# A sequential memory scan: both groups' chains woven on VectorE, products by parts, near sums over written slots

**Profile.** The page is one execution under the profiler, slowest core; times in us unless marked ns, Lnnn a source line. Parts: engine busy times, 40 slices in busy tenths (PEclk is TensorE's granted clock), DMA queues, the critical chain, the costliest instruction groups (busy, mean ns, idle before and its releaser), DMA issues. The chain is left out here.

```text
span 4448.7 us, 109537 instructions
## 1 busy us (share of the span) xinstructions
PE 3744.6 (84%) x44268; PEld 3132.7 (70%) x44268; DVE 2504.3 (56%) x8138; ACT 549.9 (12%) x1173; POOL 740.6 (17%) x1900
## 2 busy tenths in 40 slices
PE   6999999999999999697656566687998878859587
PEld 5898988769989887454424455687997778857444
DVE  4454545145455452223756888888787887852413
ACT  0101011310010112211211110101001000001011
POOL 1000000000000000000002434334343332332021
PEclk9999999999999999777855555555555555556589
DMA  1010000000000000100003110111000000021111
GB/s 37 16 17 2 16 2 16 2 6 16 2 16 16 2 1 2 25 0 4 0 10 91 32 35 29 31 29 31 26 25 32 22 29 24 22 75 46 21 39 27
DMA packets 189736, 96.97 MB, mean 22 GB/s; under 512 B 139463, under 2 KB 172535, under 8 KB 188632
## 3 DMA queue, kind: packets, MB, share of 16 engines
q1 hardware_dynamic: 183574, 84.19, 8.1%
q10 hardware_dynamic: 4626, 7.39, 0.4%
q0 software_dynamic: 1280, 2.10, 0.2%
HBM read 76.11 MB, written 15.96 MB: 21 GB/s over the span
## 5 line engine op out<-in xcount | busy, mean ns | idle before, releaser
L349 PEld LDWEIGHTS im_acc<-im_cwt,im_chan 128*128 128x128 f32 x2048 | 268.7, 191 | 123.0 <-issue 117.3
L468 ACT ACTIVATE im_a<-im_acc 128x512 f32<-128x512 f32 x256 | 152.9, 597 | 1376.7 <-PE im_acc L349 1376.7
L204 POOL DMA_DIRECT2D image_rows<-im_ho x16 | 9.6, 603 | 1761.2 <-DVEq L459 1761.2
L445 DVE COPY im_chan<-im_ring 128x512 f32<-128x512 f32 x192 | 132.8, 692 | 286.8 <-PE im_ring L296 286.8
L346 PE MATMUL im_acc<-im_u,im_e 97*128 97x512 f32 x512 | 265.3, 599 | 7.6 <-DVE im_u L439 7.6
L349 PE MATMUL im_acc<-im_cwt,im_chan 128*128 x2048 | 270.1, 274 | 0.0
L258 PE MATMUL im_ring<-im_d,im_a 128*128 128x128 f32 (+1 forms) x2048 | 242.5, 281 | 19.1 <-issue 12.9
L258 PEld LDWEIGHTS im_ring<-im_d,im_a 128*128 128x128 f32 x2048 | 239.5, 198 | 22.1 <-issue 18.5
L1641 PE MATMUL sc_ps<-H,sc_cols 128*128 128x128 f32 x768 | 231.2, 457 | 11.9 <-POOL H L1528 11.5
L439 DVE COPY im_u<-im_ring 80x512 f32<-80x512 f32 x256 | 171.6, 685 | 118.8 <-PE im_ring L290 118.8
L406 DVE COPY im_half_t<-im_ring 128x480 f32<-128x480 f32 x192 | 168.5, 903 | 116.5 <-PE im_ring L258 116.5
(11 more groups left out here) (394 smaller groups left out, 7460.3 us busy)
## 6 DMA issues: line engine op xcount, KB each, us to landing
sc_g_row<-mem_g_rows_dram SPq DMA_DIRECT2D x96, 256.0 KB, 3.5
im_wbd<-in_c_mix_dram SPq DMA_DIRECT2D x32, 400.0 KB, 6.1
sc_w_row<-mem_w_rows_dram SPq DMA_DIRECT2D x192, 64.0 KB, 2.5
sw_g_all<-sw_gates SPq DMA_DIRECT2D x8, 768.0 KB
mem_hist_h_dram<-sc_hist_h ACTq DMA_DIRECT2D x6, 512.0 KB, 3.0
mem_hist_dz_dram<-sc_hist_dz ACTq DMA_DIRECT2D x6, 512.0 KB, 3.7
mo_hist_dz<-mem_hist_dz_dram SPq DMA_DIRECT2D x8, 384.0 KB, 6.4
mo_hist_h<-mem_hist_h_dram SPq DMA_DIRECT2D x8, 384.0 KB, 6.5
```

Of the source, the lines that this page charges most:

```text
L349: mm = MM(acc[:, p % 2, m:512:4], chan[:, p % 2, m * 128:(m + 1) * 128], cwt[:, bass.ds(l, 1), :].rearrange("p a c -> p (a c)"), start=Fal ...
L468: nc.scalar.activation(a[:, g, :, :].rearrange("p c (w x) -> p (c w) x", x=32)[:, :, p * 4:p * 4 + 4], acc[:, p % 2, :].rearrange("p (c m) ...
```

**Timings so far.**

- time, median of 3 runs: 4446.72 us (4445.55 to 4456.87)
- span of the profiled execution: 4448.7 us
- first and last sigmoid of the scan begin at: 2402.2 and 3951.7 us
- TensorE busy, of the span: 3744.6 us (84%)
- VectorE busy: 2504.3 us (56%)
- GpSimd busy: 740.6 us (17%)
- ScalarE busy: 549.9 us (12%)

**Reference program.**

```python
def _mlp(params, z):
    W0, W1, P0, P1 = params
    h = z @ W0 + z @ P0
    h = jax.nn.silu(h)
    return h @ W1 + h @ P1
...
def loss_fn(params, kk, vv):
    pred = _mlp(params, kk)
    return jnp.mean((pred - vv) ** 2)

def step(carry, xs):
    cp, cm = carry
    k_t, v_t, q_t, a_t, th_t, e_t = xs
    g = jax.vmap(jax.grad(loss_fn))(cp, k_t, v_t)
    s = lambda c: c[:, :, None]
    nm = jax.tree_util.tree_map(lambda m, gg: m * s(e_t) - s(th_t) * gg, cm, g)
    np_ = jax.tree_util.tree_map(lambda p, m: p * (1.0 - s(a_t)) + m, cp, nm)
    out_t = jax.vmap(_mlp, in_axes=(0, 0))(np_, q_t)
    new_carry = jax.lax.stop_gradient((np_, nm))
    return (new_carry, out_t)
```

**Change tried.** The two groups' operations alternate one by one on VectorE, and each waits for a counter of the value that it needs. The factor 2/64 moves into constants and into values made at the stage's start, so that operations with a scalar become plain ones. TensorE begins with a value's first bf16 part and takes each further part as it appears; the form that sums several parts in one product is used in all chunks, not in the last two alone, with one reduction more on VectorE in chunks 1 to 3. The near sums run over the slots written so far, rounded up to 4, which makes five loop bodies of each chunk's one on TensorE. ScalarE stores dy and makes a second sigmoid; GpSimd forms slope and slope times weight. The hidden path takes one product with the weighted slope in place of two with the slope and the weight, and the clearing of the histories goes away. The core of the diff (the new semaphores and counting functions, the same operations for other values, and the order in chunk 0 are left out):

```diff
--- before.py
+++ after.py
                         elif what == 2:
-                            ins = V.tensor_copy(M["v_y"][:, g * G:(g + 1) * G, :].rearrange("p b t -> p (b t)"), src)
+                            ins = V.tensor_scalar(M["v_y"][:, g * G:(g + 1) * G, :].rearrange("p b t -> p (b t)"), src, 2.0 / DM, None, ALU.mult)
...
     GW = QB * NC
-    APART = 4
     with ExitStack() as ctx:
...
+                    def gradients_before(g):
+                        if i and not last:
+                            pool.wait_ge(dz_ready, count(t - 1, g))
+                            if g == 0:
+                                pool.wait_ge(g_rows_in[k], (t + 1) // 2 * 16 + (16 if k else -16 * c))
+                            P.tensor_tensor(four(z_prod[:, g, :, :], i), upto(hist_dz, g, c, i), over(g_row[:, k, 2 * GW * g:2 * GW * (g + 1)], i), ALU.mult).then_inc(zprod_ready, 1)
...
+                    def activations(g):
+                        if i:
+                            now = h_now[:, g, 0, :].rearrange("p (a c b) -> p a c b", a=2, c=2).unsqueeze(4)
+                            pool.wait_ge(h_stored, count(t - 1, g))
+                            pool.wait_ge(h_ready, count(t, g))
+                            for a in range(2):
+                                ins = P.tensor_tensor(four(prod[:, g, :, :], i)[:, a], upto(hist_h, g, c, i)[:, a], bc(now[:, a], 128, 2, QB, i), ALU.mult)
+                            made["halves", g] = s.mark(ins)
...
+                    def weighted_slope(g):
+                        if not last:
+                            if i == 0 and g == 0:
+                                pool.wait_ge(g_rows_in[k], (t + 1) // 2 * 16 + (16 if k else -16 * c))
+                            pool.wait_ge(slope_ready, count(t, g))
+                            weight = g_row[:, k, 2 * GW * g:2 * GW * (g + 1)].rearrange("p (b s) -> p b s", s=NC)[:, :, i:i + 1].rearrange("p (c b) s -> p c (b s)", c=2)
+                            P.tensor_tensor(quads(slope_g[:, g, :]), quads(slope[:, g, :]), bc(weight.unsqueeze(1), 128, 2, 2, QB), ALU.mult).then_inc(slope_g_ready, 1)
...
+                    gradients_before(0)
+                    activations(0)
+                    add_halves(0)
+                    activations(1)
+                    add_halves(1)
+                    slope_part(0)
+                    gradients_before(1)
+                    slopes(0)
+                    slope_part(1)
+                    weighted_slope(0)
+                    slopes(1)
+                    weighted_slope(1)
+                    output_weights(0)
+                    past_weights(0)
+                    past_weights(1)
+                    output_weights(1)
...
+                            def gates(g):
+                                act.wait_ge(z_ready, count(t, g))
                                 A(sg[:, g, :], z[:, g, :], ACT.Sigmoid).then_inc(sg_ready, 1)
-                                act.wait_ge(h_ready, 2 * (c * NC + 2 * i + k) + g + 1)
+                                A(not_sg[:, g, :], z[:, g, :], ACT.Sigmoid, scale=-1.0).then_inc(sg_ready, 1)
+
+                            def store_h(g):
+                                act.wait_ge(h_ready, count(t, g))
                                 A(h_at(hist_h, g, c, 2 * i + k), quads(h_now[:, g, 0, :]), ACT.Copy).then_inc(h_stored, 1)
+
+                            def store_y(g):
+                                for b2 in range(2):
+                                    act.wait_ge(dy_made, 2 * count(t, g) - 1 + b2)
+                                    A(y_at(halves[b2], g, c, 2 * i + k), dy_now[halves[b2], g, 0, own_cols[b2]], ACT.Copy).then_inc(y_stored, 1)
+
+                            gates(0)
+                            gates(1)
+                            store_h(0)
+                            store_h(1)
+                            store_y(0)
...
+                    def step_products(i, n_max):
...
+                        def output_scores(g, m):
+                            for cc in range(c):
                                 for b2 in range(2):
                                     for a in range(2):
...
+                                        MM(score_h3(g)[:, 0:m + 1, cc, own_cols[b2]], h_f[:, cc, 2 - m, a, (2 * b2 + g) * GW:(2 * b2 + g + 1) * GW],
+                                           top(h_now[:, g, 0:m + 1, (2 * a + b2) * QB:(2 * a + b2 + 1) * QB]), start=False, stop=True, skip_group_check=True)
...
+                        def forward_scores(g):
+                            pe.wait_ge(h_ready, count(t, g))
+                            first_output(g, 0, True)
+                            output_scores(g, 0)
+                            pe.wait_ge(rest_made, forward(t, g))
+                            first_output(g, 1, False)
+                            output_scores(g, 1)
+                            pe.wait_ge(parts_made, forward(t, g))
+                            output_scores(g, 2)
+                            first_output(g, 2, False).then_inc(scores_done, 1)
+
...
+                        def activation_sums(g):
+                            if n_max:
+                                pe.wait_ge(prod_ready, near_count(c, i, g))
...
+                                    mm = MM(part(hh(g), n_max), cols[:, b2, :], part(prod[:, g, 0, b2 * GW:(b2 + 1) * GW], n_max), start=b2 == 0, stop=b2 == 1)
+                                mm.then_inc(near_done, 1)
...
+                                pe.wait_ge(coef_full, past_forward(t, g))
+                                past_outputs(g, 0, True)
+                                pe.wait_ge(coef_rest, past_forward(t, g))
+                                past_outputs(g, 1, False)
+                                pe.wait_ge(coef_lo, past_forward(t, g))
+                                past_outputs(g, 2, False).then_inc(past_done, 1)
...
+                                    mm = MM(part(yy(g)[:, b2 * GW:(b2 + 1) * GW], n_max), rows_[:, b2, :], part(y_prod[:, g, :], n_max), start=True, stop=True)
+                                mm.then_inc(near_done, 1)
...
+                        def past_gradients(g, m, start):
                             for cc in range(c):
...
+                                        mm = MM(past_h3(g)[:, 2 * a + b2, 0:m + 1, :], h_t[:, cc, 2 - m, 2 * b2 + g, a * 128:(a + 1) * 128],
+                                                top(coef_h[:, g, 0:m + 1, cc, own_cols[b2]]), start=start and cc + a + b2 == 0, stop=True, skip_group_check=True)
+                            return mm
...
                         forward_scores(0)
+                        forward_scores(1)
+                        activation_sums(0)
                         forward_past(0)
-                        forward_scores(1)
+                        activation_sums(1)
+                        forward_past(1)
                         backward_scores(0)
-                        forward_past(1)
+                        output_sums(0)
+                        backward_scores(1)
+                        output_sums(1)
                         backward_past(0)
-                        backward_scores(1)
                         backward_past(1)
+
+                    step_products(0, 0)
+                    for n_max in range(4, NC + 1, 4):
+                        with pe.Fori(max(n_max - 4, 1), n_max) as i:
+                            step_products(i, n_max)
...
+                    def h_full(g):
+                        dve.wait_ge(sg_ready, 2 * count(t, g) - 1)
+                        V.tensor_tensor(h_now[:, g, 0, :], z[:, g, :], sg[:, g, :], ALU.mult).then_inc(h_ready, 1)
+
+                    def h_left(g):
+                        dve.wait_ge(h_ready, count(t, g))
+                        V.tensor_tensor(h_now[:, g, 1, :], h_now[:, g, 0, :], top(h_now[:, g, 0, :]), ALU.subtract).then_inc(rest_made, 1)
...
+                    def sum_scores(g):
+                        if c >= 1:
+                            dve.wait_ge(scores_done, forward(t, g))
+                            made["score_summed", g] = s.mark(V.reduce_sum(score_sum[:, g, 0:c, :], score_h3(g)[:, :, 0:c, :].rearrange("p m c j -> p c j m"), AX.X))
+
+                    def weigh(g):
+                        if c >= 1:
+                            dve.wait_ge(wm_ready, past_count(t, g))
+                            dve.wait_ge(step, made["score_summed", g])
+                            V.tensor_tensor(coef_y[:, g, 0, 0:c, :], score_sum[:, g, 0:c, :], wm[:, k, g, 0:c, :], ALU.mult).then_inc(coef_full, 1)
+
+                    def weigh_left(g):
+                        if c >= 1:
+                            dve.wait_ge(coef_full, past_forward(t, g))
+                            V.tensor_tensor(coef_y[:, g, 1, 0:c, :], coef_y[:, g, 0, 0:c, :], top(coef_y[:, g, 0, 0:c, :]), ALU.subtract).then_inc(coef_rest, 1)
+
...
+                    def deltas(g, b2):
...
+                        if c >= 1:
```

(141 more changed lines are left out.)

463 lines of the change are left out of this document (248 added, 215 removed).

**Outcome.** Faster: a run takes 5.1% less time than it did.

The changed kernel takes 4223.44 us, median of 4 runs (4217.62 to 4229.03), against 4447.23 us (4445.55 to 4456.87) for the kernel before. That is 224 us less by the medians; the ratio is 0.9489, with a 95% interval of 0.9472 to 0.9506. The time lies inside the predicted range and 28 us above the predicted 4195 us.

A forecast was written before the change was run, and what follows sets the result against it. VectorE and TensorE were taken to share the scan's bound, much of VectorE's busy time being dependence. Terms 120 - 15 + 60 + 40 + 45 = 250 us gave 4197 us; predicted 4195 us, between 4080 and 4330.

The forecast's parts named there:

- The weave's term: VectorE in the scan, chunks 0 to 2: a foreign operation between most dependent pairs saves 2.5 us a step, 120 us.
- added reductions: VectorE, where it leads (chunks 0 to 2): the extra reductions cost perhaps 15 us back.
- The products' term: TensorE, chunks 1 to 3: combined form halves score and gradient products, some 137 us less, perhaps 60 us on the path.
- The near sums' term: TensorE: fewer columns save a quarter of the near sums, 115 us, of which 40 us count, in chunks 4 and 5.
- The early start's term: Over the scan's steps: starting on the first part and the shorter hidden path add some 45 us.
- The way to a slower kernel: Both groups ask for TensorE at once, VectorE idles; one more microsecond a step gives 4545 us; chance of slower 0.05.

**Why the prediction was right, and where its terms were off.**

**The direction and the size were right** (250 us forecast, 224 measured), and so was the place: the stretch from the scan's first to its last sigmoid fell from 1549.5 to 1324.5 us. The main cause is that the two groups' dependent chains hold up VectorE and TensorE less than before. It has three parts that work together. With the woven order undone on VectorE and TensorE alone the kernel was 117 us slower, with each wait for one named result turned into a wait for everything marked 78 us, and with TensorE waiting for all three bf16 parts of a value 83 us. With them count the halved products of chunks 1 to 3, taken apart again for 70 us. All four undone together took 4411.06 us, so they carry 188 of the 224 us. Undone one by one they sum to 348 us, because each covers time that another also covers; none of the four numbers is a share of the gain. So it is in part luck that the forecast came within 28 us: it added its terms as if they were independent, and terms that were too small met an overlap that it left out.

**The weave's term, 120 us for VectorE less 15 for added reductions, had the right size with half of its reason.** It counted only that an operation starts 0.11 us after one on which it doesn't wait and 0.22 us after one on which it does. That is there: with the same operations in the same order, but coarse waits, the kernel took 4301.33 us, 78 us more. But in the run with the old order VectorE also waited 55.7 us for the sigmoid, against 1.5 us in the changed kernel, and the prediction gave this no term though the kernel before showed 54.2 us of it. And it put the gain into chunks 0 to 2. Undoing the order cost 2 us in chunk 0, 33, 30, 20 and 11 us in chunks 1 to 4, 2 us in chunk 5, and some 17 us between the chunks. In chunk 0 the woven order waits 15 us for the near sums (the sums over the current chunk's slots) instead, in chunk 5 TensorE is busy 92% of the time. The price of the added reductions wasn't measured; with the four parts undone, chunks 1 to 3, which have them, gained nothing and the others 14 to 16 us each, so 15 us is likely too little.

**The weave also has a cost that no term held.** In the changed kernel's scan 310 VectorE operations last over 0.15 us longer than the median of their line and shape, 111 us together, and each of them ends within 0.12 us of the end of a GpSimd operation beside it. Of the other 5573 about one in four does. The kernel before has 155 such long operations, 62 us together, and the changed kernel with the old order 149, 49 us. So the 117 us are what is left of the weave's gain after some 60 us more of this on VectorE; how much of the 60 us lies on the path wasn't tried.

**The products' term was near on the path and too large for the engine.** Forecast: some 137 us less on TensorE, 60 us on the path, most in chunk 3. With the products taken apart again in chunks 1 to 3 TensorE was busy 106 us longer and the kernel took 70 us more, 40 of them in chunk 3, 22 in chunk 2 and 4 in chunk 1.

**The near sums' term was mis-sized.** Forecast: a quarter of TensorE's time for them, 115 us, and 40 us in total. TensorE's time for them fell from 461.8 to 407.1 us, 55 us. In busy time per record such an f32 product took 0.30 us at 128 columns (58.3 us for 192 records) and 0.26 us at 32 columns (37.7 us for 144), so a quarter of the columns still cost 86% of the time. With all slots summed again from each chunk's second step on, TensorE's time for them was 25 us longer and the kernel 19 to 26 us slower (4249.16 us). The rest of the 55 us are the products of each chunk's first step, which has no near sums at all. The prediction counted this step in its mean of 9.75 slots, but gave nothing for the work that it does without. The time from a chunk's first sigmoid to its second fell from 9.4, 11.4, 13.0, 15.4, 15.2 and 16.7 us to 4.8, 7.7, 8.4, 9.4, 11.2 and 12.6 us, 27 us in sum; with the other four parts undone this step was still 12 us shorter in sum. What the missing near sums alone are worth there wasn't tried.

**The early start's term was too small.** The prediction gave the start on the first part and the shorter hidden path 45 us together, and no working. With TensorE waiting for all three parts, and nothing else undone, the kernel took 4306.02 us, 83 us more. What was expected just before that run, 4240 to 4265 us, rested on the thought that the other group's products stand ahead of most handovers. For the first activation that fails: with both groups in step TensorE waits 193.5 us for it in the changed kernel, 269.5 us with the early start undone, and 81.6 us with the old order. So this term is large because of the weave; that it is smaller without it is likely from these waits, but was not tried.

**The way to a slower kernel did not come.** It was that both groups ask for TensorE at once, while GpSimd and five loop bodies a chunk on TensorE hold VectorE up. VectorE's idle time in the scan fell, from 281 to 175 us, and the steps at which a new loop body begins show no added wait: TensorE's first weight load of a step follows the sigmoid by 0.5 to 1.7 us in all steps, by 0.5 to 1.5 us in the first of a body. Five waits of TensorE's weight loads, 21.2 us together and the longest 7.4 us, are put down to issue by the profile. They stand at the start of chunks 0 to 4 and end 0.57 us after the chunk's first sigmoid. The kernel before waits there too, until 0.96 us after it, so they are waits for the chunk's first activation and no cost of the loop bodies.

**What stays open.** Some 40 us (4411.06 against 4451.13 us of the kernel before in the same comparison) stay with the four parts undone. Some 12 us of them are the chunks' first steps, and some 20 us can be the near sums' columns. The plainer operations, dy stored by ScalarE and the shorter hidden path weren't tried by themselves.

**What to carry to other kernels.**

When two independent chains share an in-order engine and its short operations depend on one another, alternate them one by one and let each wait name the one result that it needs; with a coarse counter the same weave was 78 us slower. Weaving brings the chains into step, so that little is left to cover the first chain's handover: hand over each part of a value as soon as it is there. Look also at what the woven operations set off on another engine, here GpSimd, and whether it slows the operations behind them. Read which engine leads stage by stage, and don't add up what parts cost when undone singly: here 348 us stood for 188.

**What the runs showed of the hardware.**

Two short VectorE operations of 0.19 us start 0.10 to 0.12 us apart when the second doesn't wait for the first, and 0.22 us or more apart when it does, and the run with coarse waits shows the price in the total: 78 us with the same operations. The page "VectorE: DVE Perf Modes" of the Trainium skill, section "The DRAIN you can't avoid", says that the next operation doesn't start until the pipeline is empty, that an operation which isn't held starts earlier, and, measured on eight copies in a row, that a semaphore after each costs nothing extra. Its "Rules for kernel authors" advise to make operations fewer, not semaphores. The trace agrees with the earlier start: 0.10 to 0.12 us is less than the 0.19 us that the operation before lasts. On semaphores these short operations measured otherwise, 0.22 us against 0.11 us and 78 us in total, and the measurement decides.

A VectorE operation that mostly takes 0.19 us can take 0.92 us, and it then ends when a GpSimd operation ends. Both are from the timelines of the changed kernel in chunk 3:

```profile
3156.50 0.92 DVE L1975 TENSOR_TENSOR sc_dh<-sc_near_first,sc_past_sum 128x32 f32<-128x32 f32 x1
```

```profile
3156.39 0.98 POOL L1529 TENSOR_TENSOR H<-sc_hist_dz,sc_g_row 128x352 f32<-128x352 f32 x1 [3.01 <-DVE sc_hist_dz L2003]
```

The GpSimd operation is released by the stored gradient of group 0 and ends at 3157.37 us; the VectorE one, with two inputs from SBUF, ends at 3157.42 us. The page "SBUF — State Buffer" of the Trainium skill, section "SBUF: two separate sides", says that a VectorE operation with two SBUF inputs and a GpSimd operation that reads SBUF share one pair of ports, that whichever starts first holds it for its whole instruction, and that the other is blocked. The trace agrees with it: here with 0.92 us in place of 0.19 us, and over the scan in all 310 long VectorE operations, none of which reads PSUM and each of which ends within 0.12 us of a GpSimd operation. No run took the GpSimd operations away.

An f32 product of 32 columns costs nearly as much as one of 128 columns, 0.26 us against 0.30 us of busy time a record at the 1.2 GHz of the scan, while one weight load lasts 0.32 us, or 0.23 us of busy time a record, as loads overlap (167.2 us for 720). That the load sets the pace is possible, but no run changed it.
